# A bidirectional LSTM with a mixture-of-experts tail: row low halves on VectorE, gate biases as ScalarE operands, loop bodies of one pair

### What does this kernel compute?

```python
idx = jnp.clip(x[..., None] + offsets, 0, INP_SIZE - 1)          # 9 rows per token, B=16, T=512
h = jnp.einsum('btkh,ohk->bto', emb[idx], W) + b
xn = layernorm(h)
def step(carry, xw):                                             # H = 128, gates i, f, g, o
    h, c = carry
    i, f, g, o = jnp.split(xw + h @ U, 4, axis=-1)
    c = sigmoid(f) * c + sigmoid(i) * tanh(g)
    h = sigmoid(o) * tanh(c)
    return (h, c), h
h_fwd = lstm(xn @ Wf + bf, Uf); h_bwd = lstm(xn @ Wb + bb, Ub, reverse=True)
rep = broadcast(concat([h_fwd, h_bwd]), T)
dec = lstm(rep @ Wd + bd, Ud, return_sequences=True)
h = h + dec @ Wo + bo
out = h + moe(layernorm(h))                                      # 6 experts, top 2
```

### What was edited?

GpSimd no longer forms `rT_lo`, and `rowsT` is gone: ScalarE copies each piece from PSUM once (the high half), and VectorE forms the low half from PSUM with one operation. The copy of `hx` into `h1` and the rounding of `xn` move to ScalarE. Gate biases are per-partition operands of the activations, and their matmuls go; `bo` enters the projection by one more matmul, and the remaining bias rows take 3 partitions instead of 128. The scaling of weights is folded into the operations that split them; the decoder's weights are split in 13 pieces by ScalarE and VectorE within one pair of blocks instead of by GpSimd. Encoder loop bodies hold one pair of blocks (8 steps of each direction), so that the loops turn 28 and 32 times instead of 7 and 8.

```diff
-BODY = 4
+PARTS = 3
+ROWB = NE * D + D
...
# GpSimd
-            def embed(j, i, q, t, c, n):
-                if c:
-                    pool.wait_ge(e_evac, SEED * (j + 6))
-                    if not isinstance(j, int) or j > -5:
-                        pool.wait_ge(e_conv, SEED * (j + 5))
-                    nc.gpsimd.tensor_tensor(rT_lo[:], rowsT[:], rT_hi[:, 1 - q, :], ALU.subtract).then_inc(e_split, SEED)
+            def embed(j, i, q, t, n):
                 if n:
-                    nc.gpsimd.tensor_tensor(h1[:, bass.ds(chunk, 1), :].rearrange("p c d -> p (c d)"), hx[:], bob[:], ALU.add).then_inc(e_h1, SEED)
...
-            for j in (UD, WDF, WDB, WO):
-                n = D if j == WO else 4 * H
-                prep(g.tensor_scalar(raw[:, j, 0:n], raw[:, j, 0:n], S / HS, None, ALU.mult))
-                prep(g.tensor_copy(hi[:, j, 0:n], raw[:, j, 0:n]))
-                prep(g.tensor_tensor(lo[:, j, 0:n], raw[:, j, 0:n], hi[:, j, 0:n], ALU.subtract))
...
# ScalarE
-            a.activation(gf[d][:], z_f[d][:, k * B:(k + 1) * B], ACT.Sigmoid, scale=1 / S).then_inc(af_, 1)
+            a.activation(gf[d][:], z_f[d][:, k * B:(k + 1) * B], ACT.Sigmoid, scale=1 / S, bias=bcol[:, bias_ + 3:bias_ + 4]).then_inc(af_, 1)
...
                     if h == 5:
                         act.wait_ge(e_tr, c + SEED * 7)
-                        nc.scalar.activation(rowsT[:, 0:2 * P], pA[:, 0:2 * P], ACT.Copy, scale=SX)
-                        nc.scalar.activation(rT_hi[:, q, 0:P], pA[:, 0:P], ACT.Copy, scale=SX)
+                        nc.scalar.activation(rT_hi[:, q, 0:2 * P], pA[:, 0:2 * P], ACT.Copy, scale=SX).then_inc(e_hi, SEED // 2)
                     if h == 6:
-                        nc.scalar.activation(rT_hi[:, q, P:3 * P], pA[:, P:3 * P], ACT.Copy, scale=SX)
-                        nc.scalar.activation(rowsT[:, 2 * P:3 * P], pA[:, 2 * P:3 * P], ACT.Copy, scale=SX)
-                    if h == 7:
-                        nc.scalar.activation(rowsT[:, 3 * P:4 * P], pA[:, 3 * P:4 * P], ACT.Copy, scale=SX)
-                        nc.scalar.activation(rT_hi[:, q, 3 * P:4 * P], pA[:, 3 * P:4 * P], ACT.Copy, scale=SX).then_inc(e_evac, SEED)
+                        act.wait_ge(e_lo, c + SEED * 6 + SEED // 2)
+                        nc.scalar.activation(rT_hi[:, q, 2 * P:4 * P], pA[:, 2 * P:4 * P], ACT.Copy, scale=SX).then_inc(e_hi, SEED // 2)
+                if n:
+                    if h == 1:
+                        nc.scalar.activation(h1[:].rearrange("p c d -> p (c d)")[:, bass.ds(col, D)], hx[:], ACT.Copy).then_inc(e_h1, SEED)
                     if h == 7:
+                        act.wait_ge(e_xn32, c + SEED * 5)
+                        nc.scalar.activation(xn[:, 0:D], xn32[:], ACT.Copy).then_inc(e_xnhi, SEED)
...
# TensorE
             z = z_of(d, r, half, 0, SEED)
-            mm(z, bpart[:, ENC_B[d], cols], ones[:, 0:SEED * B], start=r in (0, 3))
-            mm(z, hi[:, WF + d, cols], x)
+            mm(z, hi[:, WF + d, cols], x, start=r in (0, 3))
...
-            with pe.Fori(0, (NCH // 2 - 4) // BODY) as i:
-                for k in range(BODY):
-                    pair(BODY * i + k, True, (True, True), (True, True))
+            with pe.Fori(0, NCH // 2 - 4) as i:
+                pair(i, True, (True, True), (True, True))
...
-                            mm(pA[:, 0:D], h_hi, hi[:, WO, 0:D], start=True)
+                            mm(pA[:, 0:D], ones[0:PARTS, :], bpart[:, NE * D:ROWB], start=True)
+                            mm(pA[:, 0:D], h_hi, hi[:, WO, 0:D])
...
# VectorE
+            def low_rows(q, cols, src, rows_k, done_, by):
+                v.scalar_tensor_tensor(out=rT_lo[0:rows_k, q, cols], in0=src, scalar=SX, in1=rT_hi[0:rows_k, q, cols],
+                                       op0=ALU.mult, op1=ALU.subtract).then_inc(done_, by)
...
+                    if t:
+                        dve.wait_ge(e_hi4, c + 2 * SEED)
+                        low_rows(q, slice(4 * P, 5 * P), pB[0:D, 0:P], D, e_r4, SEED)
...
+                if t:
+                    if h == 5:
+                        dve.wait_ge(e_hi, c + SEED + SEED // 2)
+                        low_rows(q, slice(0, P), pA[:, 0:P], P, e_lo, SEED // 2)
+                    if h == 6:
+                        dve.wait_ge(e_hi, c + 2 * SEED)
+                        low_rows(q, slice(P, 2 * P), pA[:, P:2 * P], P, e_lo, SEED // 2)
+                    if h == 7:
+                        low_rows(q, slice(2 * P, 4 * P), pA[:, 2 * P:4 * P], P, e_split, SEED)
...
+            def dec_lo(k):
+                if k < len(DEC_PIECES):
+                    j, cols = DEC_PIECES[k]
+                    dve.wait_ge(s_dhi, k + 1)
+                    v.scalar_tensor_tensor(out=lo[:, j, cols], in0=raw[:, j, cols], scalar=S / HS, in1=hi[:, j, cols],
+                                           op0=ALU.mult, op1=ALU.subtract).then_inc(s_prep2, 1)
...
-            with dve.Fori(T // 2, T, BODY * STEPS) as i:
-                for k in range(BODY):
-                    pair(i + k * STEPS, False)
+            with dve.Fori(T // 2, T, STEPS) as i:
+                pair(i, False, False, (False, False))
```

More of the change, by code:

```diff
@@ L38, with tower @@
 SW = 256.0
-BODY = 4
 LEAD = 6
+PARTS = 3
+ROWB = NE * D + D
 LEAST = -1.0e30
-def tower(nc, ids, table, conv_w, conv_b, w_in, u_in, b_in, wd, ud, bd, wo, bo,
+def tower(nc, ids, table, conv_w, conv_b, w_in, u_in, bias, wd, ud, wo, bo,
           r_w1, r_b1, r_w2, r_b2, e_w1, e_b1, e_w2, e_b2, e_w3, e_b3, out):
@@ L59, in tower @@
         lo = sb("lo", [P, 8, 4 * H], F16)
[L60 to L64, removed]
+        bcol = sb("bcol", [P, 12])
+        brow = sb("brow", [PARTS, ROWB])
+        brest = sb("brest", [PARTS, ROWB])
+        bp_hi = sb("bp_hi", [PARTS, ROWB], BF16)
+        bp_mid = sb("bp_mid", [PARTS, ROWB], BF16)
+        bp_low = sb("bp_low", [PARTS, ROWB], BF16)
+        bp_a = sb("bp_a", [PARTS, ROWB], BF16)
+        bp_b = sb("bp_b", [PARTS, ROWB], BF16)
+        bpart = sb("bpart", [PARTS, ROWB], BF16)
         ones = sb("ones", [P, P], BF16)
@@ L71, in tower @@
         convb = sb("convb", [P, D])
-        bob = sb("bob", [P, D])
         w1 = sb("w1", [P, PAIRS + 1, P])
@@ L151, in tower @@
         s_idx = sem("s_idx")
-        s_zero = sem("s_zero")
-        s_scaled = sem("s_scaled")
+        s_whi = sem("s_whi")
+        s_bias = sem("s_bias")
+        s_dec = sem("s_dec")
+        s_dhi = sem("s_dhi")
+        s_row = sem("s_row")
         s_prep = sem("s_prep")
@@ L161, in tower @@
         e_r4 = sem("e_r4")
-        e_evac = sem("e_evac")
+        e_hi4 = sem("e_hi4")
+        e_hi = sem("e_hi")
+        e_xnhi = sem("e_xnhi")
         e_idx = sem("e_idx")
         e_split = sem("e_split")
+        e_lo = sem("e_lo")
         e_conv = sem("e_conv")
@@ L220, in tower @@
         UF, UB, UD, WF, WB, WDF, WDB, WO = range(8)
-        ENC_B, DEC_B, E3_B = (0, 1), 2, 3
-        SMALL = 16 * 10
+        DEC_PIECES = [(j, slice(k * P, (k + 1) * P)) for j in (UD, WDF, WDB) for k in range(4)] + [(WO, slice(0, D))]
         FFW = 16 * 11
@@ L232, in _ @@
             sp.dma_start(convb[:], conv_b.rearrange("(a d) -> a d", a=1).broadcast_to([P, D])).then_inc(s_conv, 16)
-            sp.dma_start(bob[:], bo.rearrange("(a d) -> a d", a=1).broadcast_to([P, D])).then_inc(s_conv, 16)
-            for j, w in ((UF, u_in[0]), (UB, u_in[1]), (UD, ud)):
+            sp.dma_start(bcol[:], bias).then_inc(s_bias, 16)
+            sp.dma_start(brow[:, 0:NE * D], e_b3.rearrange("(a e) d -> a (e d)", a=1).broadcast_to([PARTS, NE * D])).then_inc(s_small, 16)
+            sp.dma_start(brow[:, NE * D:ROWB], bo.rearrange("(a d) -> a d", a=1).broadcast_to([PARTS, D])).then_inc(s_small, 16)
+            for j, w in ((UF, u_in[0]), (UB, u_in[1])):
                 sp.dma_start(raw[:, j, :], w).then_inc(s_lstm, 16)
@@ L238, in _ @@
                     sp.dma_start(raw[q * D:(q + 1) * D, j, :], w).then_inc(s_lstm, 16)
[L239 to L248, removed]
+            sp.dma_start(raw[:, UD, :], ud).then_inc(s_dec, 16)
+            sp.dma_start(raw[:, WDF, :], wd[0:H, :]).then_inc(s_dec, 16)
+            sp.dma_start(raw[:, WDB, :], wd[H:2 * H, :]).then_inc(s_dec, 16)
+            sp.dma_start(raw[:, WO, 0:D], wo).then_inc(s_dec, 16)
+            sp.wait_ge(s_const, 12)
             sp.dma_start(w1[0:D, 0:PAIRS, :].rearrange("p j (q h) -> p (j q) h", q=2), e_w1.rearrange("e d h -> d e h")).then_inc(s_ffw, 16)
@@ L390, in act_step @@
             a.wait_ge(zf_, n)
-            a.activation(gf[d][:], z_f[d][:, k * B:(k + 1) * B], ACT.Sigmoid, scale=1 / S).then_inc(af_, 1)
+            a.activation(gf[d][:], z_f[d][:, k * B:(k + 1) * B], ACT.Sigmoid, scale=1 / S, bias=bcol[:, bias_ + 3:bias_ + 4]).then_inc(af_, 1)
             a.wait_ge(zi_, n)
-            a.activation(gi[d][:, :, 1], z[:, 0:B], ACT.Sigmoid, scale=1 / S)
-            a.activation(gfc[d][:, :, 0], z[:, B:2 * B], ACT.Tanh, scale=1 / S).then_inc(ai_, 1)
```

(194 more changed lines are left out.)

89 lines of the change are left out of this document (28 added, 61 removed).

### Where does the old version spend its time?

How to read it: one execution, slowest core, us unless ns; L and a number is a source line. 1 busy time by engine, 2 the same in 40 slices (tenths; PEclk the granted TensorE clock), 3 DMA queues, 4 the chain that set the end, 5 groups by cost and what they waited for, 6 DMA issues and landing times.

```text
span 1996.6 us, 77496 instructions
## 1 busy us (share of the span) xinstructions
PE 1610.3 (81%) x25141; PEld 1303.9 (65%) x25141; DVE 1432.6 (72%) x9765; ACT 1106.9 (55%) x8906; POOL 387.9 (19%) x488
## 2 busy tenths in 40 slices
PE   3888888888868777877777688888888888888887
PEld 2766766676756655655656566666666666666665
DVE  5877877787876666666666677777777777777776
ACT  3766766676655555555555455554555555555554
POOL 5433433433340000000000011111111111111111
DMA  3111111111100000000000000000000000000000
GB/s 97 39 34 39 39 34 40 39 33 39 33 3 3 4 4 4 3 4 4 4 4 3 2 3 2 3 3 2 3 2 3 3 2 3 3 2 3 2 3 3
DMA packets 17910, 27.47 MB, mean 14 GB/s; under 512 B 12577, under 2 KB 12581, under 8 KB 17582
## 3 DMA queue, kind: packets, MB, share of 16 engines
q0 software_dynamic: 5120, 18.88, 3.5%
q1 hardware_dynamic: 12462, 4.54, 0.9%
HBM read 21.32 MB, written 2.10 MB: 12 GB/s over the span
## 4 chain that ended last, share of the span: by engine, by line
DVE 36%; PE 27%; ACT 23%; issue 12%; POOL 0%; ACTq 0%; DVEq 0%; POOLq 0%
PE z_igo_f L513 10%; DVE csf L848 9%; ACT tcf L399 8%; DVE hhif L853 6%; PE z_f_f L513 6%; DVE gfcf L842 5%; ACT gff L391 5%; PE pB L513 4%; ACT tcb L399 4%; DVE csb L848 4%; DVE hhib L853 3%; DVE h32b L855 3%; PE z_igo_b L513 2%; DVE gfcb L842 2%; PE pA L691 1%
## 5 line engine op out<-in xcount | busy, mean ns | idle before, releaser
L513 PEld LDWEIGHTS z_igo_f<-hhif,hi 128*128 128x128 f16 x3072 | 223.0, 105 | 332.0 <-DVE hhif L853 266.9
L513 PE MATMUL z_igo_f<-hhif,hi 128*128 128x16 f16 x3072 | 311.8, 182 | 156.5 <-DVE hhif L853 53.3
L399 ACT ACTIVATE tcf<-csf 128x16 f32<-128x16 f32 x1024 | 223.2, 218 | 340.6 <-DVE csf L848 339.4
L391 ACT ACTIVATE gff<-z_f_f 128x16 f32<-128x16 f32 x1024 | 185.6, 181 | 324.0 <-PE z_f_f L513 316.6
L842 DVE TENSOR_TENSOR gfcf<-gff,csf 128x16 f32<-128x16 f32 x1024 | 176.3, 172 | 187.3 <-ACT gff L391 178.8
L853 DVE SCALAR_TENSOR_TENSOR hhif<-gof,tcf 128x16 f16<-128x16 f32 x1024 | 181.1, 177 | 169.7 <-ACT tcf L399 134.9
L513 PE MATMUL z_igo_f<-hhif,lo 128*128 128x16 f16 x3072 | 288.1, 174 | 0.0
L848 DVE TENSOR_TENSOR_SCAN csf<-gif,gfcf 128x32 f32<-128x32 f32 x1024 | 227.1, 222 | 26.5 <-issue 0.3
L853 DVE SCALAR_TENSOR_TENSOR hhib<-gob,tcb 128x16 f16<-128x16 f32 x512 | 161.9, 316 | 115.6 <-ACT tcb L399 111.5
L513 PE MATMUL z_igo_f<-hlof,hi 128*128 128x16 f16 x3072 | 233.4, 174 | 0.0
L513 PEld LDWEIGHTS z_igo_f<-hhif,lo 128*128 128x128 f16 x3072 | 232.1, 109 | 0.0
(11 more groups left out here) (216 smaller groups left out, 6290.8 us busy)
## 6 DMA issues: line engine op xcount, KB each, us to landing
out_h<-yout SPq DMA_DIRECT2D x64, 32.0 KB
rows<-in_table,idx_c POOLq DMA_INDIRECT x62, 3.6
raw<-in_L_attn_Wd SPq DMA_DIRECT2D x2, 256.0 KB, 7.3
raw<-in_L_attn_Uf SPq DMA_DIRECT2D x1, 256.0 KB, 5.3
raw<-in_L_attn_Ub SPq DMA_DIRECT2D x1, 256.0 KB, 5.9
raw<-in_L_attn_Ud SPq DMA_DIRECT2D x1, 256.0 KB, 6.8
raw<-in_L_attn_Wf SPq DMA_DIRECT2D x2, 128.0 KB, 7.6
raw<-in_L_attn_Wb SPq DMA_DIRECT2D x2, 128.0 KB, 7.5
```

Source lines behind the costliest of these rows:

```text
L391: a.activation(gf[d][:], z_f[d][:, k * B:(k + 1) * B], ACT.Sigmoid, scale=1 / S).then_inc(af_, 1)
L399: nc.scalar.activation(tc[d][:], cs[d][:, :, 1], ACT.Tanh).then_inc(at_, 1)
L513: return nc.tensor.matmul(o, l, r, start=start, stop=True, skip_group_check=True)
```

### How long did it take before?

| what | value |
|---|---|
| median time | 1991.64 us |
| profiled execution, span | 1996.6 us |
| busy PE, PEld, DVE | 1610.3, 1303.9, 1432.6 us |
| busy ACT, POOL | 1106.9, 387.9 us |
| first recurrent matmul on the chain | 45.37 us |
| last pieces of the chain ahead of it: bp_mid L833, bpart L834, L836, L837 | 2.27, 0.34, 0.42, 1.23 us |
| granted TensorE clock | 1.000 |
| chain by engine | DVE 36%, PE 27%, ACT 23%, issue 12% |
| waits of PE on "issue" from 1080 to 1920 us (decoder) | none at the loop's turns |

### Did it help?

Slower: a run takes 10.4% more time than it did.

The changed kernel takes 2200.27 us (median of four runs, 2195.84 to 2200.48) against 1991.51 us for the kernel before: a ratio of 1.104, 95% interval 1.1024 to 1.1056. It is slower by 209 us.

What follows compares the result with a forecast made beforehand. The prediction took encoder loop turns and GpSimd's low half to stop the whole machine. Gains of 49 (loops), 30 (low half), 10 (prologue) and 4 us (weight preparation) sum to 93 us, so 1899 us, range 1866 to 1932.

Steps and rivals of the forecast that it cites:

- The step that failed: Encoder and decoder: removing bias matmuls gains nothing, since VectorE and ScalarE set the step; 0 us in the sum.
- The strongest way to the other side: Encoder loops: a one-pair body is fetched anew each turn, 210 us for 54, about 2104 us; chance of slower 0.06.
- The loops: Encoder loop turns: one-pair bodies remove nearly all of 54 us of stops, 60 turns give back 5: 49 us gained.
- GpSimd's low halves and its weight preparation: Encoder embedding: stall goes, half of its cost remains on VectorE, 30 us gained; decoder weight preparation off GpSimd, 4 us.
- The removed bias matmuls: Matmuls taken off TensorE: claimed to bring nothing, since VectorE and ScalarE set the step.
- The prologue: Before the encoder: loses 4.3 us of bias splitting and several GpSimd passes, 10 us gained.
- The decoder: Decoder stage: claimed to bring nothing, since VectorE and ScalarE set the step there.

### Why was the prediction wrong?

It forecast 1899 us (1866 to 1932); the kernel takes 2200.27 us. The main cause is the bias operand that the change gives to the four gate activations. With the operand taken off and nothing else touched the kernel took 1887.36 us; with the operand alone added to the kernel before, that kernel took 2309.51 us (1994.59 us without it on that chip). So it costs 313 to 315 us and outweighs everything that the change gains.

- **The step that failed.** The prediction said that the removed bias matmuls and the decoder bring nothing, "since there VectorE and ScalarE set the step". It priced what left TensorE and gave no price to what took its place on ScalarE, one of the two engines that it had just named as the limit. Each gate went from about 183 to about 270 ns, and the next gate starts 0.15 to 0.16 us after the last instead of 0.06 to 0.08. In the decoder the chain then runs through the gates f, i and g one behind the other (0.27, 0.17 and 0.17 us on it), where without the operand it holds the gate f alone (0.19 us) and goes on to VectorE: taking the operand away shortened the decoder by 122.8 us, 0.24 us per step. It had nothing to win there, since the kernel before adds the decoder's gate bias once, ahead of the loop. In the encoder ScalarE became the limit at 1.07 us per direction and step, where VectorE's order, with its wait for tanh, had set 0.89 us: 2 x 0.18 us over 512 steps, 184 us (measured: 1114.1 us with the operand, 930.5 without). Together that is the 306 us by which the two traced spans differ (2194.0 - 1887.7).

- **The price stood in the trace before.** The kernel before already had one activation with a bias operand from memory, beside one of the same shape and type without it (groups by form of the kernel before, 1200 to 1900 us):

```profile
L474 ACT ACTIVATE g<-z_igo_b,b 128x128 f32<-128x128 f32 x153 | 51.2, 390 | 0.0
L469 ACT ACTIVATE g<-pB 128x128 f32<-128x128 f32 x204 | 44.5, 269 | 12.5 <-PE pB L513 12.5
```

  The difference is 121 ns on 128 columns. Taken for the eight gates of an encoder step, 8 x 0.12 us in a step of 1.78 us (an estimate), it would have warned at once. The Trainium skill states it too: "ScalarE: Activation LUTs", section "What ACT_TABLE_LOAD costs", gives 186 ns plus 0.833 ns per element with immediate scale and bias, and about 93 ns more for each per-partition pointer operand. The traces here agree roughly: 80 to 95 ns more at 16 columns, 121 ns at 128.

- **The strongest way to the other side** was named as a loop body fetched anew at each turn, 2104 us. That did not happen: no instruction packet was moved from 700 to 1100 us. The time came out above it by another mechanism.

- **The loops** were forecast at 49 us, 54 us of stops less 5 us at the new turns. With bodies of one pair alone the encoder was 43.4 us shorter (1008.2 against 1051.6 us) and the whole kernel 37 us (1957.67 against 1994.59). The mechanism was right and the size near: some 10 of the 54 us came back in the encoder instead of 5, and 5 us went in the decoder, for which no run shows the cause. The stops on the chain were also wider spread than the forecast read them, 4.0 to 4.9 us in the first half and not 4.1 to 4.3, which leaves their sum as it was.

- **GpSimd's low halves and its weight preparation** were forecast at 30 and 4 us, since half of the embedding's 1.0 us per block was to remain on VectorE. VectorE's four new operations took about what was estimated (283, 292, 292 and 398 ns), but almost all of it fits into the time in which VectorE had waited for tanh (ahead of `hhif` 31.7 us in 191 steps before, 10.1 us in 192 steps without the operand). Without the operand four steps with an embedding take 7.30 us and four without 7.21 us on average (by the forward tanh of the cell, 100 to 440 and 600 to 920 us), against 8.26 and 7.24 us before: 0.09 us per block remain, not 0.5. Between the kernel with the loops alone and the changed kernel without the operand, the encoder's length differs by 78 us (1008.2 and 930.5 us), where 34 were forecast. By these rates 55 to 65 us of it are the embedding (an estimate, for 60 blocks); the rest, with the weight preparation and the lighter copies on ScalarE, was not taken apart.

- **The removed bias matmuls** were forecast to bring nothing, and in the encoder's second half, where no embedding runs, that held: four steps took 7.26 us with them (the kernel with the loops alone) and 7.21 us without (the changed kernel without the operand).

- **The prologue** was forecast at 10 us. It gave 11.0 from one trace to the other (45.37 and 34.35 us), but two other kernels with the old prologue had it at 43.82 and 41.40 us, so 7 to 11 us is what the runs show.

- **The decoder** was forecast to keep its length. Even without the operand it was 922.9 us where it had been 899.6, because its two bias matmuls per block, one of them new, are 3 rows high and make TensorE stop. Over 128 rows, 125 of them zero, the decoder took 900.0 us and the whole kernel 1866.5 us. With the operand on the gates the 3-row matmuls mattered less: the decoder took 1045.7 us with them in the changed kernel, and 1040.0 us in the kernel before with the operand added, which has none.

Apart from the operand, the forecast gain of 93 us was 107 us (1994.59 - 1887.36), and 1887.36 us lies inside the forecast range. That it came so near is partly luck: the embedding and the weights gave some 44 us more than forecast, the decoder lost 23 us that were not forecast, and the loops gave less.

### What carries over to other kernels?

Work that moves from one engine to another has to be priced on the engine that receives it, in the place where it lands: in the encoder, eight bias matmuls per four steps, whose removal was worth 0.05 us per four steps in the second half (7.26 against 7.21 us), became an operand on eight gates of every step, each some 85 ns longer, on the engine that the recurrence runs through. Look in the trace before for an instruction that already has the new form, such as an activation with an operand, and compare it with its like without. And a matmul of few rows among matmuls of full height was slower here than one of full height padded with zeros.

### What did the runs show of the hardware?

- An activation of 128 x 16 from PSUM takes 178 to 192 ns without a bias operand and 258 to 283 ns with one, and in the encoder the next one starts 0.15 to 0.16 instead of 0.06 to 0.08 us later. A tile of zeros, one column for all gates and a column of its own for each give the same. No run gave the gates a bias in any other form.
- A matmul of 3 rows between matmuls of 128 rows cost more time than the same matmul over 128 rows, 125 of them zeros: two of them per block made the decoder 22.9 us longer (922.9 against 900.0 us, both without the operand), 0.36 us per block. The Trainium skill, "TensorEngine Tiling (Array Packing)", section "Key Properties", says that changing the tiling mode drains TensorE. The stops at both edges agree with it, but no run here shows which mode the 3-row matmuls ran in.
- A loop body of four pairs stopped TensorE for 3.4 to 4.9 us at each turn, with instruction packets moved in the stops (4 from 849 to 853 us, 3 from 254.5 to 258.6 us); with bodies of one pair no packet was moved from 700 to 1100 us, and what the list of waits of the kernel with the loops alone still has for ScalarE is 31 stops of 0.2 us at most.
- While GpSimd formed `rT_lo` from memory, VectorE's `hhib` averaged 473 ns, with loop bodies of four pairs and of one alike; once VectorE did it from PSUM, `hhib` averaged 175 ns in the changed kernel without the operand.
